# Order of the squares, the first scores and the output projection at a row's end in a local-attention block

**Profiler page.** How to read it: one execution, slowest core, us unless ns; L and a number is a source line. 1 busy time by engine, 2 the same in 40 slices (tenths; PEclk the granted TensorE clock), 3 DMA queues, 4 the chain that set the end, 5 groups by cost and what they waited for, 6 DMA issues and landing times.

```text
span 2523.6 us, 43414 instructions
## 1 busy us (share of the span) xinstructions
PE 1966.8 (78%) x14880; PEld 1231.2 (49%) x14880; DVE 1579.5 (63%) x2479; ACT 1237.9 (49%) x2826; POOL 1052.1 (42%) x838
## 2 busy tenths in 40 slices
PE   2788888759898896589888873796687888884696
PEld 1555555424555554355555542683344644642485
DVE  6677777557979976667777746584443344335486
ACT  2465656447979975465565544243322222234242
POOL 2455555335767765354555515232231033003333
PEclk9899999976979978698899995898799999896798
DMA  6000000020000001000000012204000000000202
GB/s 212 1 1 1 2 2 1 2 88 13 22 18 24 22 21 41 0 2 1 2 1 2 2 47 82 58 23 142 0 0 0 1 0 0 0 0 13 66 22 66
DMA packets 43928, 63.32 MB, mean 25 GB/s; under 512 B 7504, under 2 KB 33488, under 8 KB 42736
## 3 DMA queue, kind: packets, MB, share of 16 engines
q1 hardware_dynamic: 39232, 51.96, 6.7%
q0 software_dynamic: 4544, 9.35, 1.2%
HBM read 45.26 MB, written 21.18 MB: 26 GB/s over the span
## 4 chain that ended last, share of the span: by engine, by line
issue 31%; PE 17%; DVE 4%; ACT 3%; DMA 1%; POOL 1%; SPq 1%; DVEq 0%; POOLq 0%; ACTq 0%
PE PS L1723 3%; PE PS L1705 2%; PE PS L1707 1%; PE PS L1706 1%; PE PS L448 1%; PE PS L1713 1%; DVE arena L757 1%; ACT arena L635 1%; DVE arena L770 1%; PE PS L471 1%; PE PS L412 1%; PE PS L500 1%; PE PS L318 1%; ACT arena L619 1%; DMA arena<-sorted_x 1%
## 5 line engine op out<-in xcount | busy, mean ns | idle before, releaser
L1497 POOL TENSOR_TENSOR arena<-arena 128x1024 f32<-128x1024 f32 x128 | 300.0, 2365 | 144.0 <-ACT arena L1431 144.0
L949 POOL TENSOR_TENSOR arena<-arena 128x512 f32<-128x512 f32 x128 | 138.9, 1087 | 249.6 <-DVE arena L791 247.9
L757 DVE SCALAR_TENSOR_TENSOR arena<-PS,fcol,big 128x512 f32<-128x512 f32 x256 | 178.9, 745 | 99.4 <-ACT arena L611 92.6
L635 ACT ACTIVATE arena<-PS,arena 128x128 f32<-128x128 f32 x512 | 180.7, 370 | 119.1 <-DVE arena L784 118.7
L318 PE MATMUL PS<-arena_r 128*128 128x512 f32 x216 | 126.5, 586 | 126.6 <-DVE arena L757 56.5
L1405 PE MATMUL PS<-con,arena 128*128 128x128 f32 x1024 | 163.5, 307 | 45.6 <-DVE arena L1481 44.2
L1405 PEld LDWEIGHTS PS<-con,arena 128*128 128x128 f32 x1024 | 124.4, 155 | 121.3 <-issue 96.6
L1431 ACT ACTIVATE arena<-PS,arena 128x512 f32<-128x512 f32 x256 | 155.1, 688 | 56.2 <-DVE arena L1462 54.5
L1481 DVE COPY arena<-PS 128x512 f32<-128x512 f32 x256 | 166.4, 685 | 24.8 <-PE PS L1405 24.4
L1442 ACT ACTIVATE arena<-arena 128x512 f32<-128x512 f32 x256 | 162.6, 636 | 23.3 <-DVE arena L1469 17.2
L1462 DVE TENSOR_REDUCE arena<-PS 128x4 f32<-128x2048 f32 x64 | 146.7, 2292 | 29.3 <-PE PS L1387 29.3
(11 more groups left out here) (366 smaller groups left out, 4897.6 us busy)
## 6 DMA issues: line engine op xcount, KB each, us to landing
big<-in_gu SPq DMA_DIRECT2D x16, 512.0 KB, 8.0
sorted_x<-in_slots SPq DMA_DIRECT2D x2, 2515.5 KB, 14.2
arena<-sorted_x SPq DMA_DIRECT2D x6, 774.0 KB, 7.2
big<-in_dn SPq DMA_DIRECT2D x16, 256.0 KB, 8.4
arena<-expert_y SPq DMA_DIRECT2D x16, 256.0 KB, 3.3
big<-in_wqkv SPq DMA_DIRECT2D x2, 1536.0 KB, 8.5
arena<-q_split SPq DMA_DIRECT2D x96, 32.0 KB
arena<-k_split SPq DMA_DIRECT2D x96, 32.0 KB
```

Of the source, the lines that this page charges most:

```text
L635: act.activation(pr[:, u % 2, t, :], PS[:, u % 2, t * P:(t + 1) * P], ACT.Exp, bias=nmax[:, u % 2, t:t + 1], accum_out=psum_[:, u % 2, t:t ...
L757: v.scalar_tensor_tensor(t_prod[:, j % 2, 2 * half + i, :], PS[:, pair_bank(r, j) + half, :], fcol[:, layer, kind + half:kind + half + 1], ...
L949: g.tensor_tensor(pn[:, u % 2, :, :], pr[:, u % 2, :, :], pinv[:, u % 2, :].unsqueeze(2).broadcast_to([P, TPB, P]), ALU.mult).then_inc(s(" ...
L1497: g.tensor_tensor(a, a, mk[:, hp, 2 * half:2 * half + 2, :], ALU.mult).then_inc(s("a_masked"), 1)
```

**Old kernel.**

- time, median of 3: 2515.07 us
- profiled execution: 2525.46 us, span 2523.6 us, granted clock 0.879
- TensorE busy over the span: 1966.8 us (78%)
- VectorE: 1579.5 us (63%)
- ScalarE: 1237.9 us (49%)
- GpSimd: 1052.1 us (42%)
- 85 to 640 us (first block, with its edges): TensorE 458.03 of 555.00 us, VectorE 375.07, ScalarE 324.79
- 1000 to 1490 us (second block, with its edges): TensorE 393.08 of 490.00 us, VectorE 325.46, ScalarE 264.91

**Computes.**

```python
def _layer(x, wqkv, qs, ksc, wo, lg, lb, w1, b1, w2, b2):
    h = shift_token(x)                      # second half of the features comes from the token before
    q, k, v = jnp.split(h @ wqkv, 3, axis=-1)      # 8 heads of 64
    q, k = l2norm(q) * qs, l2norm(k) * ksc
    q, k = rotary_xpos(q, k)
    o = local_attention(q, k, v)            # windows of 64, softmax over own and previous window
    x = x + o @ wo
    h = layernorm(shift_token(x)) * lg + lb
    a, g = jnp.split(h @ w1 + b1, 2, axis=-1)
    return x + (a * gelu(g)) @ w2 + b2
for l in range(2):
    x = _layer(x, ...)
```

**Change tried.** Three lists are reordered; no instruction is added or dropped. ScalarE squares the third unit ahead of the root of the second, and the fourth ahead of the fourth head copy and the third root; it does the next row's first exponentials ahead of the shifted copy of the hidden input. TensorE does the next row's first scores ahead of the output projection. VectorE takes the next row's first two maxima ahead of scaling the third unit.

```diff
@@ ffn_pe, row(r)
                 values(r, 3)
                 total(2)
-                attended(r)
                 if nx is not None:
                     scores(nx, 0)
+                attended(r)
                 total(3)
@@ ffn_act, row(r)
                 take_heads(r, 2)
+                square(2)
                 norm(1)
-                square(2)
+                square(3)
                 take_heads(r, 3)
                 norm(2)
-                square(3)
                 if nx is not None:
+                    exponentials(nx, 0)
                     hidden_input(r)
-                    exponentials(nx, 0)
@@ ffn_dve, row(r)
                 scale(0)
                 rotated(3)
                 scale(1)
-                scale(2)
-                attended(r)
                 if nx is not None:
                     maxima(nx, 0)
                     maxima(nx, 1)
+                scale(2)
+                attended(r)
```

**Effect.** New time over old: 0.9947, so faster.

The kernel takes 2500.24 us (median of 12 runs, 2495.98 to 2517.18) where the kernel before takes 2516.82 us (12 runs, 2504.59 to 2523.34): a ratio of 0.9947, interval 0.9923 to 0.997. That is 16.6 us of the 39 us that were forecast, and outside the forecast range of 2458 to 2496 us.

The account below looks back on a forecast made before the run. The prediction took a chain across engines at each local-attention row's end, with VectorE waiting for ScalarE's squares, as the bound; 2.8 us at each of 14 boundaries made 39 us, 2515 - 39 = 2476 us, range 2458 to 2496.

Parts of the forecast that it names:

- The claim that ScalarE's squares held up VectorE and TensorE: Row end: VectorE's second products wait for squares behind ScalarE's root; VectorE idles 2.10 and 4.18 us, TensorE 3.09 and 1.57.
- the output projection (3.60 us) follows and ends near 398: Row end: after first scores ending near 394.5, the output projection ends near 398, where its result was taken at 400.16.
- The 2.8 us counted for each boundary: Row boundaries: about 6 us gained at first scores, 2 to 3 at output projection; 2.8 us counted, 14 times.
- the sum: Both local-attention blocks: 2.8 us at each of 14 row boundaries makes 39 us, 2515 to 2476 us.
- Moving the scores was counted as free: Row end: scores run near 392 to 394.5 before the output projection; maxima, unit three's scaling and exponentials fit beside it.
- The forecast's own way to a loss, 2550 us: Row end: squares release VectorE no earlier, scores delay output projection 2.5 us, 14 times 35 us; over 1% slower: 0.04.

**Why the prediction was wrong.**

The forecast was 2476 us (2458 to 2496), 39 us under the kernel before; measured were 2500.24 us against 2516.82. **The main cause of the small gain is TensorE's clock:** the new order leaves TensorE idle for some 3 us in front of the next row's first scores, and behind that gap the scores and the output projection run in part at the lower clock. With three useless matmuls put into the gap the kernel took 2471.73 us in place of the 2498.75 of the full change run beside it.

The four orders side by side, in one row each, in us from the start of the third of the four projections for the next row's queries and keys; the last column is the mean length of a block (one of the two local-attention blocks, with seven row boundaries):

| kernel | first scores start | output projection added | block |
|---|---|---|---|
| before | 16.35 | 18.49 | 484.1 |
| full change | 10.67 | 18.27 | 481.0 |
| full change, gap filled | 10.43 | 16.61 | 459.0 |
| earlier squares alone | 12.57 | 13.65 | 449.4 |

**The claim that ScalarE's squares held up VectorE and TensorE was right.** VectorE's wait for them fell from 92.6 to 6.3 us, the fourth projection started where it was forecast (385.17 for 385.6), and so did the first scores (391.92 for 392). The row began 0.42 us earlier than before; without that lead the two starts are 385.6 and 392.3.

**The step that failed: "the output projection (3.60 us) follows and ends near 398".** It was priced at the duration it had when TensorE came to it from nearly unbroken work. In the new order TensorE waits 2.7 to 3.1 us (3.97 at one boundary) for VectorE's scaling before the scores; behind that gap its granted clock falls from 2.4 to 1.2 GHz, in some rows with the scores, in others only behind them. In one row read from the traces the output projection took 5.18 us for 3.60, and its result was added at 399.52 in place of the forecast 398. The sixteen output projections took 91.5 us of TensorE in place of 57.7, the scores 146.7 in place of 133.6. With the gap filled they took 63.5 and 130.9, together 44 us less, and the two blocks were together 44 us shorter (459.0 in place of 481.0, twice). The forecast had given the two blocks 39 us and they gained 6, so the clock is more than the whole shortfall there.

The profile before held the warning. Its own fourth projection of those four, after 3.09 us of idle time, ran with 0.63 us for each matmul, where the same matmuls take 0.39 us in the kernel after; the window of it shows a clock of 0.51:

```profile
387.70:391.20 3.50, 3.48 (x18) 2.44 (x20) 3.18 (x5) 0.00 (x0) 1.94 (x3) 0.51 0.02 5
```

The change removed that gap and made a new one in front of longer work.

**The 2.8 us counted for each boundary lay between the gains at two places.** The row's own times, 400.16 - 398, give 2.2 us at the output projection, which would have made some 30 us in all, and 6 us at the scores. With the gap filled the row gained 1.9 us at the one and 5.9 at the other, and a boundary 3.6 us (25.1 us a block). So the sum was near the kernel whose clock doesn't fall, and a little low. That this kernel's 2471.73 us lie within 5 us of the forecast is in part luck: its blocks gained more than forecast, and its stages behind the second block took 1023.3 us where the kernel before took 1017 to 1020, which no run explains.

**Moving the scores was counted as free; it costs even at full clock.** The order with its gap filled has blocks of 459.0 us, the earlier squares alone 449.4, both with the high clock at these boundaries: 9.6 us a block, 1.4 us a boundary. The earlier squares alone, with the scores left behind the output projection, took 2445.01 us, 74 us under the kernel before on that chip (2519.27 us), or 5.0 us for each boundary. From the end of the fourth unit's last products to the addition of the output projection pass 370.53 - 366.06 = 4.5 us with the earlier squares alone, 379.82 - 372.38 = 7.4 us with the filled gap, 399.52 - 390.43 = 9.1 us in the full change. The output projection needs only the head copy, which is ready early; the scores need VectorE's scaling, which is late. Put first, they make the ready work wait for the unready. Together with the scores the change also moved VectorE's maxima ahead of the third unit's scaling, so that VectorE waits for the scores too, and ScalarE's exponentials; no run moved these apart, so the share of each is open. The forecast's own way to a loss, 2550 us, had the squares bring nothing and the scores delay the output projection. With the scores moved and the squares left late the kernel took 2614.46 us, 95 us over the kernel before: the delay was real, and the clock (0.54 over 11 us in one row) came on top.

**What the sum left out altogether: stages that weren't touched.** In the mean of three traces before and two after the span fell by 24 us, and the two blocks account for about 6 of them (484.1 - 481.0, twice). The rest lies in the full attention and behind it, whose instructions are the same: 502.6 and 1018.7 us before, 490.6 and 1013.2 after. One kernel's full attention took 506.2 and 495.6 us in two runs, so much of that is chance; whether the change favours a better clock there on average isn't settled by five traces. By these traces most of the small gain lies outside the two blocks, so not even all of the 16.6 us is shown to come from the change.

**What to carry to other kernels.**

Before one piece of TensorE's work is put ahead of another, look at which of the two has its operands first: ready work belongs in the gap, or the gap opens. Price work behind a gap at the clock that the profile shows behind a gap of about that length, not at its usual duration; in this kernel behind some 3 us of idle time the 3.6 us of output projection took 4.8 to 6.5 us at 27 of 28 row boundaries. And when a change has two parts, run each alone: here the earlier squares were worth 74 us, and moving the scores ahead of the output projection took 54 of them back (2498.75 - 2445.01).

**What the runs showed of the hardware.**

Behind idle time of 2.7 to 3.1 us (3.97 at one boundary) ahead of the scores, the output projection ran in part at TensorE's lower clock at 27 of 28 row boundaries (4.80 to 6.49 us); at one, behind 2.70 us, it did not (3.70 us). The fall need not come at the end of the idle time: in one row the scores behind it still had a clock of 0.94 and the output projection after them 0.71, in another the scores themselves had 0.50. With the earlier squares alone, TensorE's idle time ahead of the output projection was 1.3 us, and all 14 took 3.70 us. After 5.00 us of idle time the next 11.04 us had a clock of 0.54. Filling the gap with useless fp32 matmuls made the kernel 27 us faster. And a stage of about 500 us whose instructions don't change took 495.6 and 506.2 us in two runs of one kernel, with mean clocks of 0.87 and 0.84; differences of 10 us in a single trace of this kernel say nothing about a change elsewhere.
